# Moving two of three output tiles to the end of a slot, in the last slots of a graph and slice-attention kernel

## What was changed

In slots 10 to 14 of the last batch only the first of the three tiles is finished at the beginning of the slot. The product and the add of the second and the third are put at the end of the slot: on VectorE behind the statistics of x2 (and the unpacking of segments, where there is one), on TensorE behind the logits. SyncE's program stays as it is, so the loads and stores keep their order. (`ending` has three tiles in these slots, one in all others; slot 15 has one.)

```diff
@@ VectorE, pair
                     ending = to_finish(n, p, s) if finish else []
-                    for m, slot, q in ending:
+                    for m, slot, q in ending[:1]:
                         finish_tile(m, slot, q)
...
                     v.bn_aggr(mv2[:, :], stats2[:, :]).then_inc(ln2_var_ready, 1)
                     if exists(n + 4):
                         unpack_segments()
+                    for m, slot, q in ending[1:]:
+                        finish_tile(m, slot, q)
                     if mixing:
                         mix_steps(b, i, s, 2)
@@ TensorE, pair
                     ending = to_finish(n, p, s) if finish else []
-                    for m, slot, q in ending:
+                    for m, slot, q in ending[:1]:
                         pe.wait_ge(keys_ready, n + 4 if exists(n + 4) else TOTAL)
                         pe.wait_ge(out_ready, m + 2)
                         finish_tile(m, slot, q + 1, b - 1 if mixing else b)
...
                     if finish:
-                        pe.wait_ge(out_ready, ending[-1][0] + 3)
+                        pe.wait_ge(out_ready, ending[0][0] + 3)
...
                     mm(bank[5][:, :], ones[0:1, :], blog, start=False, stop=True).then_inc(logits_psum, 1)
+                    for m, slot, q in ending[1:]:
+                        pe.wait_ge(keys_ready, n + 5 if exists(n + 5) else TOTAL)
+                        pe.wait_ge(out_ready, m + 2)
+                        finish_tile(m, slot, q + 1, b)
                     if mixing:
                         mix_steps(b, i, s, 2)
```

## The computation

```python
x = x + gnn(adj, layernorm(x))       # first 25 neighbours of each token: gather, maximum, linear, relu
y = layernorm(x)
sw = softmax((y @ W_x.T + b_x) @ W_slice.T ...)          # per token: 8 heads x 64 slices
st = einsum('bhnc,bhng->bhgc', fx, sw) / (sw.sum(2) + 1e-5)   # needs all tokens of the batch
ot = hydra(st)                                           # small, per batch
x = x + einsum('bhgc,bhng->bhnc', ot, sw)... @ out_w.T + out_b
```

## Where the time went without the edit

| | |
|---|---|
| time, median of 3 runs | 4218.81 us (4215.69 to 4222.08) |
| profiled execution: its own time, its span | 4220.01 us, 4218.2 us |
| VectorE busy | 3102.7 us (74%) |
| GpSimd busy | 3068.0 us (73%) |
| TensorE busy, ScalarE busy | 2493.0 us (59%), 1705.5 us (40%) |
| mean granted TensorE clock | 0.721 of full speed |
| one gather: busy, and the idle time ahead of the next | 0.95 us, 0.30 us |

### One profiled run, no edit

How to read it: one execution, slowest core, us unless ns; L and a number is a source line. 1 busy time by engine, 2 the same in 40 slices (tenths; PEclk the granted TensorE clock), 3 DMA queues, 4 the chain that set the end, 5 groups by cost and what they waited for, 6 DMA issues and landing times.

```text
span 4218.2 us, 39686 instructions
## 1 busy us (share of the span) xinstructions
PE 2493.0 (59%) x7792; PEld 1395.0 (33%) x7792; DVE 3102.7 (74%) x5765; ACT 1705.5 (40%) x4940; POOL 3068.0 (73%) x3252
## 2 busy tenths in 40 slices
PE   2444445655567556675566655666556655667677
PEld 1222222322334233342333332333233432334335
DVE  6766768867788767787778877878768877678643
ACT  3443443443444443444444443444434444334220
POOL 6777777777777777777777777777777777777740
PEclk7667666677777777677677777767777776777777
DMA  7555555555556565556555565556555565555532
GB/s 238 172 172 166 164 168 166 164 184 186 174 177 197 179 195 177 175 184 194 174 187 181 183 202 172 177 174 198 189 186 175 176 200 177 180 165 180 177 117 82
DMA packets 342740, 747.27 MB, mean 177 GB/s; under 512 B 73195, under 2 KB 189551, under 8 KB 326128
## 3 DMA queue, kind: packets, MB, share of 16 engines
q0 software_dynamic: 153600, 419.64, 33.2%
q1 hardware_dynamic: 170480, 291.64, 20.1%
q10 hardware_dynamic: 18432, 33.56, 2.1%
HBM read 660.67 MB, written 83.89 MB: 177 GB/s over the span
## 4 chain that ended last, share of the span: by engine, by line
POOL 32%; PE 15%; DVE 15%; issue 13%; ACT 10%; DVEq 7%; DMA 4%; ACTq 1%; SPq 1%; POOLq 0%
POOL sb_gathered L571 32%; DVE sb_agg L749 8%; DVEq L751 5%; ACT sb_mask L964 3%; ACT sb_expo L973 3%; DMA sb_gathered<-normed_table,sb_indices 3%; PE bank L1125 2%; PE bank L1197 2%; ACT sb_mask L967 2%; PE bank L1136 1%; PE bank L1270 1%; PE bank L1217 1%; DMA sb_sw_cur<-turned_weights 1%; ACTq L966 1%; PE bank L1254 1%
## 5 line engine op out<-in xcount | busy, mean ns | idle before, releaser
L571 POOL DMA_INDIRECT sb_gathered<-normed_table,sb_indices x3200 | 3056.2, 955 | 994.4 <-issue 987.1
L749 DVE TENSOR_REDUCE sb_agg<-sb_gathered 128x256 f32<-128x6400 f32 x128 | 1402.5, 10957 | 0.0
L1197 PE MATMUL bank<-sb_gnn_w,sb_h_t 128*128 128x256 f32 x1024 | 469.4, 637 | 719.0 <-ACT sb_h_t L1013 719.0
L973 ACT ACTIVATE sb_expo<-bank,sb_head_neg 128x64 f32<-128x64 f32 x1024 | 304.5, 323 | 1447.9 <-DVE sb_head_neg L726 1447.9
L1197 PEld LDWEIGHTS bank<-sb_gnn_w,sb_h_t 128*128 128x128 f32 x1024 | 316.7, 324 | 829.0 <-ACT sb_h_t L1013 761.4
L964 ACT ACTIVATE sb_mask<-sb_adj_t 128x2048 bf16<-128x2048 int32 x128 | 503.1, 3930 | 35.4 <-DMA sb_adj_t<-in_adj 35.4
L1192 PE MATMUL bank<-sb_ident,sb_agg_f 128*128 128x128 f32 x256 | 73.7, 382 | 498.8 <-DVE sb_agg_f L752 498.7
L984 ACT ACTIVATE sb_swt_out<-bank 128x128 f32<-128x128 f32 x512 | 134.4, 277 | 532.6 <-PE bank L1143 532.6
L1146 PE MATMUL bank<-sb_sw,sb_xn 128*128 128x512 f32 x512 | 342.9, 808 | 0.0
L1136 PE MATMUL bank<-sb_mask,sb_pack 128*128 128x256 bf16 x1024 | 190.5, 349 | 218.7 <-ACT sb_mask L967 193.2
L1217 PE MATMUL bank<-sb_wlog,sb_xn_t 128*128 128x512 f32 x512 | 266.5, 645 | 60.6 <-ACT sb_xn_t L1024 60.6
(11 more groups left out here) (198 smaller groups left out, 3637.5 us busy)
## 6 DMA issues: line engine op xcount, KB each, us to landing
sb_adj_t<-in_adj SPq DMA_DIRECT2D x128, 1024.0 KB, 6.6
sb_gathered<-normed_table,sb_indices POOLq DMA_INDIRECT x3200
turned_weights<-sb_swt_out ACTq DMA_DIRECT2D x128, 256.0 KB, 6.1
sb_sw_cur<-turned_weights SPq DMA_DIRECT2D x112, 256.0 KB, 6.7
sb_x_t<-in_x SPq DMA_DIRECT2D x128, 128.0 KB
sb_xn_t<-normed_table SPq DMA_DIRECT2D x128, 128.0 KB, 6.9
x_rows<-sb_x SPq DMA_DIRECT2D x128, 128.0 KB
sb_ln_x<-in_x SPq DMA_DIRECT2D x112, 128.0 KB
```

The costliest lines, as they stand in the source:

```text
L571: pool.indirect_dma_start(out=gathered[:, s, k * C:(k + 1) * C], out_offset=None, in_=tables[own], in_offset=bass.IndirectOffsetOnAxis(ap= ...
L749: v.tensor_reduce(agg[:, :], gathered[:, s, :].rearrange("p (k c) -> p c k", k=S), AX_X, ALU.max).then_inc(gather_free, 1)
L973: last = nc.scalar.activation(expo[:, cols], bank[5][:, cols], ACT.Exp, bias=head_neg[:, h:h + 1], accum_out=head_sum[:, h:h + 1])
L1197: mm(bank[4][:, 0:C], h_t[:, k, :], wg[:, k, :], start=(k == 0), stop=False)
```

## Timing with the edit

Run time went up by 0.58%.

The changed kernel took 4242.17 us (median of 6 runs, 4236.33 to 4252.24) beside 4216.37 us for the kernel before (6 runs, 4213.43 to 4222.08). The ratio is 1.0058 with a 95% interval of 1.0047 to 1.0068: slower by 25 us, 20 to 29.

A forecast was written before the change was run, and what follows sets the result against it. VectorE's own chain was taken to bound the last slots. 48.5 us leave and 71 come, net 22; with 7 for late first adds about 28 us, 4247 us. Predicted 4246 us, 8 times in 10 between 4232 and 4257.

The forecast's parts named there:

- That the gathers don't set the pace there: Last slots: VectorE's own chain binds, not the gathers; last gather issued at 4062.50 us, last reduction started at 4075.08.
- What leaves: Slots 10 to 14, first to third add: VectorE's waits for two successive matmul groups go, in all 48.5 us.
- What comes: Slot ends: VectorE waits out normalisation, transposes and logits, then two products and adds; 71 us for five slots.
- the forecast 13.7 us: End of one slot: 7.1 us waiting out the logits plus 6.6 us for two product groups, adds and handovers.
- Its add comes perhaps 1.5 us late in each of five slots: 7 us: First add of a slot: late because TensorE's first group awaits loads queued behind both tiles' stores; 7 us in all.
- some 7 us: Next slot's loads: they land this long after going out, and only then does TensorE's first product group start.
- The forecast way to the other side: Slots run ahead, normalisation and logits hide, 48.5 us largely kept: 4210 us; faster by over 0.2% given 0.04.

## Review

### Why the prediction was right, and the steps that missed

The forecast was 4246 us, 27 above the 4218.81 us that it started from. Measured was 4242.17 us, 26 above the kernel before by the medians and 25 by the ratio (1.0058, interval 1.0047 to 1.0068).

**Main cause.** In these slots the end is set by VectorE's own chain. Before, the next slot's reduction (11 us) started as soon as the statistics of x2 were done, and ScalarE's normalisation and TensorE's logits ran under it. The change puts two adds ahead of that reduction, and TensorE makes their products only behind the logits, so VectorE now waits out normalisation, logits and product with nothing to do: 12.59 us ahead of the second add in slot 13, 67.7 us ahead of the adds in five slots where it had been 44.4. That the wait for the logits alone is enough was shown by the kernel before with this wait added and nothing moved: 29 us slower (ratio 1.0068, 1.0051 to 1.0085). That it is also what the change costs was shown by the changed kernel with the two products put ahead of the logits: 4 us faster than the kernel before (ratio 0.9990, 0.9980 to 0.9999), with the adds still at the end of the slot. The wait is paid once a slot: with only the third tile moved to the end the kernel was as much slower, 25 us (ratio 1.0060, 1.0043 to 1.0077), as with two.

**That the gathers don't set the pace there: held.** No reduction of slots 11 to 15 had idle time before it in either kernel. GpSimd issued its last gather at 4066.96 us in the changed kernel, 33.4 us before the last reduction; in the kernel before it was 12.6 us.

**What leaves, forecast at 48.5 us: measured 50.0 us.** The early part of the slots, from the start of the reduction to the end of the statistics, shrank from 158.4 to 108.4 us. The forecast took it from the gaps between first and third add.

**What comes, forecast at 71 us: 72.0 us more, but by two errors that cancel.** The forecast 71 us are the whole ends of the slots, from the statistics to the next reduction. They were 16.3, 13.5, 13.4, 16.2 and 15.8 us, 75.2 in all, 4 us more than forecast. And nothing was taken off for the 3.2 us that lay there in the kernel before (1.7 us each in slots 10 and 11). The 16.3 us of slot 10 hold the mask that ScalarE makes ahead of the normalisation, as forecast. Slots 11 and 12 are within 0.3 us of the forecast 13.7 us. Slots 13 and 14 are over 2 us above it, by TensorE's clock (below), which was not forecast. The two terms, 48.5 out and 71 in, gave 22 us net, and the slots lost 21.9.

**The step that missed: "Its add comes perhaps 1.5 us late in each of five slots: 7 us".** It was forecast that the stores of the late tiles hold up the next slot's loads, so that the first tile's product comes late. The loads did go out 0.46 us behind the reduction's start, and the product did meet a slow TensorE, but the loads landed sooner than assumed, and TensorE, with the logits already behind it, began at once when they did. The changed kernel's timeline, slot 13 (SyncE's queue and TensorE):

```profile
4025.17 10.91 DVE L749 TENSOR_REDUCE sb_agg<-sb_gathered 128x256 f32<-128x6400 f32 x1
4025.63 0.38 SPq L449 DMA_DIRECT2D sb_xn_t<-normed_table  x1
4026.10 0.40 SPq L433 DMA_DIRECT2D sb_sw_cur<-turned_weights  x1
...
4028.55 0.66 PE L1182 MATMUL bank<-sb_ident,sb_xn_t 128*128 128x128 f32 x2 [3.94 <-DMA sb_xn_t<-normed_table]
...
4029.82 3.75 PE L1127 MATMUL bank<-sb_mix,sb_sw_cur 128*128 128x256 f32 x8 [0.61 <-DMA sb_sw_cur<-turned_weights]
4033.50 0.50 PEld L1130 LDWEIGHTS bank<-sb_bias_rows,sb_ones 1*128 1x128 f32 x2 [0.65 <-issue]
4033.50 1.03 PE L1130 MATMUL bank<-sb_bias_rows,sb_ones 1*128 1x256 f32 x2
...
4036.44 0.41 DVE L720 TENSOR_TENSOR sb_out_t<-sb_x_back,bank 128x256 f32<-128x256 f32 x1
```

TensorE could read xn_t 2.9 us after its load's issue and the slice weights 3.7 us after theirs, not "some 7 us"; in slot 14 xn_t took 4.6 us. The whole-run medians of the kernel before, 6.9 and 6.7 us, didn't hold here. The product began 4.7 us after the reduction's start, where in the kernel before slot 14's began 7.4 us after it, behind the logits. It ended at 4034.5, 1.5 us before the reduction did; in slots 11 to 15 it was 1.0 to 1.9 us. The first add followed the reduction's start by 11.3 us in every slot, as before (11.3 to 11.4). The 7 us were 0.

**What was luck.** With this term the sum was 28 us, 2 above the 26 between the medians; without it it would have been 22, 4 below. So the total owes some of its nearness to a term that was nothing. The profiled executions differ by 22.9 us, the medians by 26; what makes the 3 us between the two is not shown, beyond the scatter of single runs (4236 to 4252 us).

**The forecast way to the other side** was that the early release of the transposes and the exponentials hides normalisation and logits, so that most of the 48.5 us are kept. It didn't happen in the changed kernel, since TensorE's order kept the products behind the logits. With the products put ahead of them, normalisation and logits no longer held VectorE up, but the kernel gained 4 us, not most of what left: each of the two products was still waited for, and the ends of the slots still grew by 41.0 us.

The Trainium skill, page "PSUM — Partial Sum Buffer", section "Engine vs sequencer instructions", states that VectorE's queue is strictly first in, first out, and that TensorE's matmuls start and complete in program order. The trace agrees: the reduction, with its data there, stood 12.59 and 2.83 us behind the two adds in slot 13, and no product passed the logits that stood ahead of it.

### What to carry to other kernels

Before an instruction is moved to a quieter place, ask what the engine would have started there, and what the other engine has to finish first. A wait put ahead of a long independent instruction exposes the work of other engines that had run under it: here one tile moved to the end of five slots lengthened these ends by 51.4 us, and the second by 20.6 more. A late consumer needs its producer moved ahead of what it doesn't depend on: the same VectorE order was 25 us slower or 4 us faster than before by TensorE's order alone.

### What the runs showed of the hardware

Slots with the same work differed by TensorE's clock. The changed kernel's rows of slot 10 and of slot 13 for the logits' bias and the product behind it:

```profile
3946.85 1.12 PE L1220 MATMUL bank<-sb_bias_rows,sb_ones 1*128 1x512 f32 x2
...
3947.91 1.99 PE L1127 MATMUL bank<-sb_mix,sb_sw_cur 128*128 128x256 f32 x8
...
4052.88 2.07 PE L1220 MATMUL bank<-sb_bias_rows,sb_ones 1*128 1x512 f32 x2
...
4054.88 3.57 PE L1127 MATMUL bank<-sb_mix,sb_sw_cur 128*128 128x256 f32 x8
```

The granted clock in two stretches of slot 13 (window, its length, busy time and instructions by engine, granted TensorE clock, DMA share, GB/s):

```profile
4045.20:4050.00 4.80, 2.82 (x11) 1.27 (x10) 1.03 (x3) 2.86 (x14) 3.58 (x5) 1.00 0.54 178
4050.00:4056.00 6.00, 5.80 (x9) 2.14 (x10) 0.00 (x0) 0.15 (x1) 4.48 (x6) 0.61 0.37 106
```

It stood at 2.4 GHz (1.00) in the stretch where TensorE was busy 2.82 of 4.80 us, and fell to a mean of 0.61, most of it at 1.2 GHz, in the next, where the logits and the product ran. The same eight matmuls then took 3.57 us instead of 1.99, and the ends of slots 13 and 14 were over 2 us longer than those of slots 11 and 12. What let the clock fall was not tested. A wait of VectorE alone is not enough: in the kernel before with only the wait for the logits added, the logits' bias took 1.12 us and the eight matmuls behind it 1.89 us in all five slots.
